# Attention values written to every fourth column of their PSUM bank

## Chip, cores and metric

The kernel runs on one core of one Trainium2 chip. The metric is the device time of one execution in microseconds (us); less is better. The profile and the trace come from one profiled execution of the same program.

## What is computed

A one-layer language model tower over 2048 tokens of width 512: an embedding with a low-rank addition, a causal attention block with 16 heads of width 128, and a mixture of 32 experts of which each token uses 8. The part that the change touches is the attention of one head and the sum over heads. Cut from the reference:

```python
scores = jnp.einsum('bqhd,bkhd->bhqk', q, k) / ATTN_SCALE
scores = jnp.where(causal[None, None], scores, jnp.zeros((), dtype=scores.dtype))
max_v = jnp.max(jnp.abs(scores), axis=-1, keepdims=True)
sgn = jnp.sign(scores)
attn_w = sgn * jnp.exp(sgn * scores - max_v)
attn = attn_w / (jnp.sum(jnp.abs(attn_w), axis=-1, keepdims=True) + 1e-06)
z = jnp.einsum('bkhd,bhqk->bqhd', v, attn)
out = jnp.einsum('bqhd,hdm->bqm', z, W_O) + b_O
```

## The kernel before

The program has four phases, one after the other: embedding (to about 130 us), attention, output projection with the routing of tokens, experts. The change touches the second and the third.

**Attention.** The 2048 queries are 16 tiles of 128 rows, in four groups of four tiles. For a head the tiles run in the order of the groups 0, 1, 3, 2 (`TILES`). Tile i needs i + 1 key tiles. Every operand of a product is kept as a high and a low half in f16, so that each product is three matmuls. One step of the loop (`step`) takes one tile through all engines, as a software pipeline that is written out by hand for each engine; the steps of one head follow each other in the order 0 to 15, and a head's last stages run beside the next head's first ones. In a step:

- TensorE (`step`, L593) makes the scores of tile p (`scores`, L540, three score banks), turns the signed weights of tile p - 3 by transposes (`turn`, L556, two banks `p_turn`), multiplies the values of tile p - 4 (`values`, L571, into `p_z`), and, in 12 of 16 steps, makes one of the 12 pieces of the next head's projections (`project`, L519, one bank `p_proj`). The order in its queue is score 0, turn 0, score 1, turn 1, values 0 and 1, score 2, a quarter of the projection, turn 2, score 3, a quarter, turn 3, values 2 and 3, half of the projection.
- ScalarE takes the absolute value and the sign of the scores (L776, L777), the exponentials (L782), and the high halves of the turned weights (L793).
- VectorE reads the projections (L643 to L653), the low halves of the turned weights (`low_halves`, L692, L700), the maxima and the sums (L667 to L689), and once for each group of four tiles the values (`read_z`, L704).
- GpSimd puts the signs on (L892), adds the rotated halves (L867) and makes low halves (L874, L880, L897).

`values` adds three matmuls of 128 columns for each key tile: `v_hi` and `v_lo` are the weights that are loaded, the turned attention weights are streamed, and the result of tile i goes to the 128 columns from (i % 4) * 128 on of the bank of its group, so that four tiles fill the 512 columns of a bank. There are two such banks, `p_z[0]` and `p_z[1]`.

The inverses of the sums of a group are four columns of 128 (`inv_total`). They go through memory and come back as one row of 512 on all partitions (`inv_row`), in which the inverse of query n of tile j stands at column 4n + j. `read_z` therefore reads `inv_row` with a step of four and `p_z` without a step, and writes `z` without a step. `z` is then split in two halves (L801, L897) and stored (L505).

**Output projection.** For each tile t of 128 tokens `output` (L1113) adds 16 heads times three matmuls of 512 columns; 128 columns of the stored `z` are the weights that are loaded (`zs`), the output weights are streamed. Its own work for tile t is cut into three parts, between which the routing of earlier tiles runs.

Of the kernel before, what the change touches and what calls it, by code (L numbers as in the profile page):

```python
# [10 lines left out]
P = 128  # L11
# [5 lines left out]
ALU = mybir.AluOpType  # L17
# [27 lines left out]
PS = 256.0  # L45
ZS = 64.0
# [4 lines left out]
def wait(eng, sem, n):  # L51

    if isinstance(n, int) and n <= 0:
        return
    eng.wait_ge(sem, n)
# [8 lines left out]
def banks(i):  # L64

    return [(b, min(4, i + 1 - b)) for b in range(0, i + 1, 4)]
# [12 lines left out]
def bank_no(p):  # L79

    return sum(len(banks(i)) for i in TILES[:p])
# [216 lines left out]
def attention_phase(nc, d, x_hi, x_lo, early):  # L298
# [6 lines left out]
    with ExitStack() as ctx:  # L305
# [20 lines left out]
        inv_row = [sb(f"inv_row{i}", [P, 512]) for i in range(2)]  # L326
        wt_hi = [sb(f"wt_hi{i}", [P, NT, P], F16) for i in range(2)]
        wt_lo = [sb(f"wt_lo{i}", [P, NT, P], F16) for i in range(2)]
        z = sb("z", [P, 512])
# [6 lines left out]
        p_z = [ps(f"p_z{i}", [P, 512]) for i in range(2)]  # L336
# [181 lines left out]
        def _(pe):  # L518
# [52 lines left out]
            def values(h, parity, p, quarter):  # L571

                i, q = TILES[p], p // 4
                if quarter >= len(banks(i)):
                    return
                if quarter == 0:
                    if p % 4 == 0:
                        wait(pe, z_read, 4 * h + q - 1)
                    pe.wait_ge(proj_split, NPB * h + 3 * (i // 4) + 3)
                    pe.wait_ge(wt_split, NBK * h + bank_no(p + 1))  # L580
                b0, m = banks(i)[quarter]
                cols = slice(i % 4 * P, (i % 4 + 1) * P)
                for b in range(b0, b0 + m):
                    for x, (vx, wx) in enumerate(((v_hi, wt_hi), (v_hi, wt_lo), (v_lo, wt_hi))):
                        last = pe.matmul(p_z[q % 2][:, cols], vx[parity][:, b, :], wx[p % 2][:, b, :],  # L585
                                         start=(b == 0 and x == 0), stop=(b == i and x == 2))
                if i % 4 == 3 and b == i:
                    last.then_inc(pv_done, 1)
# [4 lines left out]
            def step(h, parity, i, prev):  # L593
                filler = filler_at(h, i, 0, prev)
                fill = lambda quarters: project(filler[0], (parity + filler[1]) % 2, filler[2], quarters) if filler else None
                behind = lagged(h, i, LAG, prev)
                turned = lagged(h, i, LAG + 1, prev)
                score = lambda n: scores(h, parity, i, n) if i < NT else None
                flip = lambda n: turn(behind[0], behind[2], n) if behind else None
                value = lambda n: values(turned[0], (parity + turned[1]) % 2, turned[2], n) if turned else None  # L600
                score(0)
                flip(0)
                score(1)
                flip(1)
                value(0)
                value(1)
                score(2)
                fill((0,))
                flip(2)
                score(3)  # L610
                fill((1,))
                flip(3)
                value(2)
                value(3)
                fill((2, 3))
# [4 lines left out]
        def _(v):  # L620
# [83 lines left out]
            def read_z(h, g):  # L704
                m = 4 * h + g
                v.wait_ge(pv_done, m + 1)
                v.wait_ge(inv_row_in[g % 2], 16 * (2 * h + g // 2 + 1))
                wait(v, z_split, m)
                by_tile = lambda row: row[:, :].rearrange("p (j n) -> p j n", n=P)
                v.scalar_tensor_tensor(by_tile(z), by_tile(p_z[g % 2]), ZS / PS,  # L710
                                       inv_row[g % 2][:, :].rearrange("p (n j) -> p j n", n=P), ALU.mult,
                                       ALU.mult).then_inc(z_read, 1)

            for k in range(NPB):
# [3 lines left out]
            def step(h, parity, i, prev):  # L718
                behind = lagged(h, i, LAG, prev)
                behind = lagged(h, i, LAG, prev)  # L720
                if got := filler_at(h, i, 1, prev):
                    read_projection(got[0], (parity + got[1]) % 2, got[2])
                if got := group_at(h, i, LAG + 3, prev):
                    read_z(got[0], got[2])
                if behind:
                    low_halves(behind[0], behind[2], (0,))
                if behind:
                    low_halves(behind[0], behind[2], (1,))
                if got := lagged(h, i, 2, prev):
                    sum_up(got[0], got[2])  # L730
                if i < NT:
                    maximum_first(h, i)
                if behind:
                    low_halves(behind[0], behind[2], (2,))
                if behind:
                    low_halves(behind[0], behind[2], (3,))
                if i < NT:
                    maximum(h, i)
                if prev is False and WO_AT < i <= WO_AT + H:
                    wo_low(i - WO_AT - 1)  # L740
                if i == SPLIT_AT and prev is True:
                    w_low(h + 1)
# [192 lines left out]
def output_phase(nc, d, wo_hi, wo_lo, route):  # L935
# [3 lines left out]
    with ExitStack() as ctx:  # L939
# [15 lines left out]
        row = [sb(f"row{i}", [P, ROW]) for i in range(3)]  # L955
# [153 lines left out]
        def _(pe):  # L1109
# [1 line left out]
            pe.wait_ge(consts_set, 2)  # L1111

            def output(t, heads):  # L1113
                cols = slice(t % 4 * P, (t % 4 + 1) * P)
                for h in heads:
                    if h == 0:
                        wait(pe, acc_done, t - 1)
                    if t % 4 == 0 and h % PART == 0:
                        pe.wait_ge(zs_in[t // 4 % 2][h // PART], 16 * (t // 8 + 1))
                    for p, (half, w) in enumerate(((0, wo_hi), (0, wo_lo), (1, wo_hi))):  # L1120
                        last = pe.matmul(p_out[t % 2][:, :], zs[t // 4 % 2][:, 2 * h + half, cols], w[:, h, :],
                                         start=(h == 0 and p == 0), stop=(h == H - 1 and p == 2))
                if H - 1 in heads:
                    last.then_inc(out_done, 1)
# [31 lines left out]
            for t in range(NT + 3):  # L1156
                if t < NT:
                    output(t, range(RANK_AT))
                if 0 <= t - 2 < NT:
                    rank(t - 2)  # L1160
                if t < NT:
                    output(t, range(RANK_AT, FIRST))
                if 0 <= t - 1 < NT:
                    turn(t - 1)
                if t >= 3:
                    fill_lists(t - 3)
                if t < NT:
                    output(t, range(FIRST, H))
                if 0 <= t - 1 < NT:
                    logits(t - 1)  # L1170
                if t == NT + 1:
                    pe.wait_ge(summed, NT + 1)
                    pe.matmul(p_plan[0:E, 0:P], taken_sum[:, :], ones[:, :], start=True, stop=True).then_inc(plan_pe, 1)
# [523 lines left out]
```

## Time and profile before

| what | before |
|---|---|
| median of 3 runs | 2852.97 us (2842.52 to 2853.45) |
| profiled execution | 2853.47 us |
| its span | 2851.7 us |

The span is the stretch from the first to the last recorded instruction of the profiled execution; 1.8 us lie around it. Engines are PE (TensorE's matmuls), PEld (its weight loads), DVE (VectorE), ACT (ScalarE), POOL (GpSimd) and SP (SyncE). A granted clock of 1.00 is TensorE's upper level of 2.4 GHz, 0.50 its lower of 1.2 GHz. A matmul's duration in a row is from its start to the end of its last column; matmuls overlap, so what a matmul takes of the engine is read from the distance between two starts, not from its duration.

### The profile page before, as it was taken

What the parts mean: (1) busy time and instruction counts of PE and PEld (TensorE: products, weight loads), DVE (VectorE), ACT (ScalarE), POOL (GpSimd) and SP (SyncE); (2) the same over time, 40 slices, a digit from 0 to 9 for tenths busy, and PEclk for the clock granted to TensorE, in tenths of its full rate; (3) what the DMA queues carried; (4) which work ended last, traced back from release to release, by engine and by line L of the source; (5) the groups of instructions that cost most, each with busy time, mean ns of one, the idle gap of its engine ahead of it and who ended that gap; (6) DMA issues with size and microseconds to landing.
All of it is one profiled execution on the core that took longest, in us unless ns stands there. A gap on an engine that the chain in (4) does not pass through costs nothing. (4 is left out here: it accounts for less than half of the span.)

```text
span 2851.7 us, 71033 instructions
## 1 busy us (share of the span) xinstructions
PE 2467.2 (87%) x23840; PEld 1727.0 (61%) x23840; DVE 2127.3 (75%) x4125; ACT 1813.2 (64%) x3683; POOL 1960.7 (69%) x2074
## 2 busy tenths in 40 slices
PE   7679988988988988888889888669978999999993
PEld 2356666666666666666666666534436767776772
DVE  6279988998998988998998998847774444454552
ACT  1188887887887887887887888820004444444541
POOL 5378888898888888888888888621105655666662
PEclk9889999999999999999999999889989999999996
DMA  5143233232232232222222222353318888888888
GB/s 171 32 120 101 58 86 84 61 91 84 61 91 84 62 90 79 66 89 78 68 87 81 64 88 77 99 198 116 116 39 220 194 197 200 202 184 198 171 193 238
DMA packets 206580, 329.30 MB, mean 115 GB/s; under 512 B 28800, under 2 KB 130048, under 8 KB 199744
## 3 DMA queue, kind: packets, MB, share of 16 engines
q1 hardware_dynamic: 167776, 231.23, 25.9%
q0 software_dynamic: 37632, 91.25, 16.1%
q8 instruction: 155, 2.54, 0.4%
q10 hardware_dynamic: 864, 3.03, 0.3%
q14 instruction: 153, 1.25, 0.1%
HBM read 374.06 MB, written 122.83 MB: 174 GB/s over the span
## 5 line engine op out<-in xcount | busy, mean ns | idle before, releaser
L892 POOL TENSOR_TENSOR a<-a,sign 128x512 f32<-128x512 f32 (+3 forms) x640 | 639.6, 1025 | 189.5 <-ACT a L782 165.7
L700 DVE SCALAR_TENSOR_TENSOR wt_lo<-p_turn,wt_hi 128x512 f16<-128x512 f32 (+3 forms) x640 | 370.9, 606 | 102.5 <-ACT wt_hi L793 96.0
L776 ACT ACTIVATE a<-p_score 128x512 f32<-128x512 f32 (+3 forms) x640 | 364.8, 570 | 109.6 <-PE p_score L552 109.6
L585 PE MATMUL p_z<-wt_hi,v_hi 128*128 128x128 f16 x2176 | 388.6, 221 | 16.3 <-DVE wt_lo L700 16.3
L567 PE MATMUL p_turn<-ident_a,a 128*128 128x128 f32 x2176 | 344.0, 277 | 67.7 <-DVE wt_lo L700 54.3
L1445 POOL DMA_INDIRECT scratch_sum<-y,tok_at x160 | 253.8, 1586 | 216.3 <-ACT y L1514 117.7
L585 PE MATMUL p_z<-wt_lo,v_hi 128*128 128x128 f16 x2176 | 388.6, 221 | 0.0
L585 PE MATMUL p_z<-wt_hi,v_lo 128*128 128x128 f16 x2176 | 388.6, 221 | 0.0
L1475 PE MATMUL p_up<-xd_hi,wd 128*128 128x128 f16 x3840 | 351.2, 223 | 36.8 <-DVE xd_lo L1550 19.4
L567 PEld LDWEIGHTS p_turn<-ident_a,a 128*128 128x128 f32 x2176 | 258.0, 142 | 192.1 <-issue 81.9
L777 ACT ACTIVATE sign<-p_score 128x512 bf16<-128x512 f32 (+3 forms) x640 | 369.2, 577 | 0.0
L793 ACT ACTIVATE wt_hi<-p_turn 128x512 f16<-128x512 f32 (+3 forms) x640 | 357.6, 577 | 16.9 <-PE p_turn L567 14.2
L1475 PE MATMUL p_up<-xd_lo,wd 128*128 128x128 f16 x1920 | 341.5, 223 | 0.0
L1475 PEld LDWEIGHTS p_up<-xd_hi,wd 128*128 128x128 f16 x3840 | 307.7, 100 | 44.7 <-issue 23.3
L689 DVE TENSOR_REDUCE total<-a 128x1 f32<-128x128 f32 (+15 forms) x256 | 326.7, 1276 | 0.3 <-POOL a L892 0.3
L782 ACT ACTIVATE a<-a,bias 128x128 f32<-128x128 f32 (+15 forms) x256 | 324.6, 1268 | 1.3 <-DVE bias L682 1.3
L529 PE MATMUL p_proj<-x_hi,w_hi 128*128 128x512 f16 x512 | 201.3, 393 | 75.0 <-DVE by_sin L653 71.0
L552 PE MATMUL p_score<-k_hi,q_hi 128*128 128x512 f16 (+3 forms) x640 | 224.4, 351 | 35.0 <-ACT sign L777 24.2
L585 PEld LDWEIGHTS p_z<-wt_hi,v_hi 128*128 128x128 f16 x2176 | 214.6, 99 | 37.7 <-issue 29.6
L535 PE MATMUL p_proj<-w_hi,x_hi 128*128 128x128 f16 x1024 | 186.8, 223 | 47.3 <-DVE by_sin L653 46.3
L867 POOL TENSOR_TENSOR by_cos<-by_cos,by_sin 128x512 f32<-128x512 f32 x128 | 162.6, 1270 | 93.3 <-DVE by_sin L653 90.6
L552 PE MATMUL p_score<-k_hi,q_lo 128*128 128x512 f16 (+3 forms) x640 | 224.2, 350 | 0.0
(181 smaller groups left out, 6676.6 us busy)
## 6 DMA issues: line engine op xcount, KB each, us to landing
wd<-scratch_wsplit SPq DMA_DIRECT2D x160, 1280.0 KB
we_in<-in_wexp SPq DMA_DIRECT2D x256, 160.0 KB, 2.7
scratch_wsplit<-we SPq DMA_DIRECT2D x256, 160.0 KB, 2.3
inv_row<-scratch_inv SPq DMA_DIRECT2D x64, 256.0 KB, 3.4
scratch_z<-z_half SPq DMA_DIRECT2D x64, 256.0 KB, 2.0
zs<-scratch_z SPq DMA_DIRECT2D x16, 1024.0 KB, 11.3
w_in<-in_wqkv SPq DMA_DIRECT2D x16, 768.0 KB, 4.3
sum<-scratch_sum SPq DMA_DIRECT2D x8, 1024.0 KB, 10.5
```

The source lines that it names most:

```text
L552: last = pe.matmul(p_score[s][:, 0:m], qx[parity][:, i * P:(i + 1) * P], kx[parity][:, c0:c0 + m], start=(x == 0), stop=(x == 2))
L567: last = pe.transpose(p_turn[s][:, j * P:(j + 1) * P], a[i % 4][:, (b + j) * P:(b + j + 1) * P], ident[:, :])
L585: last = pe.matmul(p_z[q % 2][:, cols], vx[parity][:, b, :], wx[p % 2][:, b, :], start=(b == 0 and x == 0), stop=(b == i and x == 2))
L689: v.tensor_reduce(total[p // 4 % 2][:, i % 4:i % 4 + 1], a[i % 4][:, 0:P * (i + 1)], AX.X, ALU.add, apply_absolute_value=True).then_inc(to ...
L700: v.scalar_tensor_tensor(wt_lo[p % 2][:, b:b + m, :], p_turn[(bank_no(p) + n) % 2][:, 0:m * P].rearrange("p (j n) -> p j n", j=m), PS, wt_ ...
L776: act.activation(a[i % 4][:, c0:c0 + w], p_score[s][:, 0:w], ACT.Abs, scale=SCORE).then_inc(abs_done, 1)
L777: act.activation(sign[i % 4][:, c0:c0 + w], p_score[s][:, 0:w], ACT.Sign).then_inc(sign_done, 1)
L782: act.activation(a[i % 4][:, 0:P * (i + 1)], a[i % 4][:, 0:P * (i + 1)], ACT.Exp, bias=bias[:, i % 4:i % 4 + 1]).then_inc(exp_done, 1)
L793: act.activation(wt_hi[p % 2][:, b:b + m, :], p_turn[(bank_no(p) + n) % 2][:, 0:m * P].rearrange("p (j n) -> p j n", j=m), ACT.Copy, scale ...
L892: pool.tensor_tensor(a[i % 4][:, cols], a[i % 4][:, cols], sign[i % 4][:, cols], ALU.mult).then_inc(signed_done, 1)
L1445: pool.indirect_dma_start(d[f"sum{a}"], at, y[n % G][:, :], None, compute_op=ALU.add).then_inc(added[a], 16)
L1475: last = pe.matmul(p_up[u % 2][:, m * P:(m + 1) * P], we[u][:, half, w], x[u % 2][:, c, :], start=(c == 0 and p == 0), stop=(c == DC - 1 a ...
```

## The change

```diff
@@ values
-                cols = slice(i % 4 * P, (i % 4 + 1) * P)
+                cols = slice(i % 4, 512, 4)
@@ read_z
-                by_tile = lambda row: row[:, :].rearrange("p (j n) -> p j n", n=P)
-                v.scalar_tensor_tensor(by_tile(z), by_tile(p_z[g % 2]), ZS / PS,
-                                       inv_row[g % 2][:, :].rearrange("p (n j) -> p j n", n=P), ALU.mult,
+                v.scalar_tensor_tensor(z[:, :], p_z[g % 2][:, :], ZS / PS, inv_row[g % 2][:, :], ALU.mult,
                                        ALU.mult).then_inc(z_read, 1)
@@ output
-                cols = slice(t % 4 * P, (t % 4 + 1) * P)
+                cols = slice(t % 4, 512, 4)
```

Query n of tile j now stands at column 4n + j of `p_z`, of `z`, of `z_half`, of the stored array and of `zs`. Three access patterns change: the matmuls of `values` write their 128 f32 results to PSUM with a step of four elements (16 bytes); `read_z` reads `p_z` and `inv_row` and writes `z` without a step; and the weight loads of `output` read 128 f16 elements of `zs` with a step of four elements (8 bytes). No instruction, wait or transfer is added, removed or moved.

## Rows read from the trace of the kernel before

**Rows 1.** The page: span, then busy time, share and instructions of each engine.

```profile
span 2851.7 us, 71033 instructions
PE 2467.2 (87%) x23840; PEld 1727.0 (61%) x23840; DVE 2127.3 (75%) x4125; ACT 1813.2 (64%) x3683; POOL 1960.7 (69%) x2074
```

**Rows 2.** Busy time by stretch: stretch, its length, busy us (instructions) of each engine, clock.

```profile
core 0: us, PE busy (x) PEld busy (x) DVE busy (x) ACT busy (x) POOL busy (x), PEclk, DMA share, GB/s
577.00:1662.00 1085.00, 963.57 (x9643) 698.09 (x9641) 981.23 (x1383) 918.08 (x1864) 930.60 (x1054) 1.00 0.27 78
1894.00:2110.00 216.00, 211.47 (x1232) 104.91 (x1232) 152.11 (x594) 14.63 (x45) 28.25 (x31) 0.99 0.34 127
```

**Rows 3.** Line 751 (once a head): the whole span; then 250 to 480 us alone.

```profile
L751 ACT ACTIVATE w_hi<-w_in x15: 1467/1473/1474, 145.0 to 1662.9; 128x1536 f16<-128x1536 f32 x15
...
L751 ACT ACTIVATE w_hi<-w_in x2: 1472/1473/1474, 262.2 to 370.0; 128x1536 f16<-128x1536 f32 x2
```

**Rows 4.** Timeline of PE, steady part: start, length, instruction, how many merged.

```profile
692.68 0.22 PE L585 MATMUL p_z<-wt_hi,v_hi 128*128 128x128 f16 x1
...
693.96 0.22 PE L585 MATMUL p_z<-wt_hi,v_lo 128*128 128x128 f16 x1
...
695.20 0.38 PE L552 MATMUL p_score<-k_hi,q_hi 128*128 128x512 f16 x1
695.42 0.38 PE L552 MATMUL p_score<-k_lo,q_hi 128*128 128x512 f16 x1
695.63 0.38 PE L552 MATMUL p_score<-k_hi,q_lo 128*128 128x512 f16 x1
...
1011.97 1.04 PE L567 MATMUL p_turn<-ident_a,a 128*128 128x128 f32 x8
1012.84 0.22 PE L585 MATMUL p_z<-wt_hi,v_hi 128*128 128x128 f16 x1
```

**Rows 5.** The page's costliest groups: count, busy us, mean ns, idle before.

```profile
L585 PE MATMUL p_z<-wt_hi,v_hi 128*128 128x128 f16 x2176 | 388.6, 221 | 16.3 <-DVE wt_lo L700 16.3
L567 PE MATMUL p_turn<-ident_a,a 128*128 128x128 f32 x2176 | 344.0, 277 | 67.7 <-DVE wt_lo L700 54.3
L529 PE MATMUL p_proj<-x_hi,w_hi 128*128 128x512 f16 x512 | 201.3, 393 | 75.0 <-DVE by_sin L653 71.0
L552 PE MATMUL p_score<-k_hi,q_hi 128*128 128x512 f16 (+3 forms) x640 | 224.4, 351 | 35.0 <-ACT sign L777 24.2
L535 PE MATMUL p_proj<-w_hi,x_hi 128*128 128x128 f16 x1024 | 186.8, 223 | 47.3 <-DVE by_sin L653 46.3
```

**Rows 6.** Whom PE waited for, 577 to 1662 us: us in total, times, longest.

```profile
PE p_proj L529 <- DVE by_sin L653: 42.3, 39, 2.5
PE p_proj L535 <- DVE by_sin L653: 24.2, 23, 1.7
PE p_turn L567 <- DVE wt_lo L700: 22.6, 31, 1.0
PE p_z L585 <- DVE wt_lo L700: 9.2, 34, 0.4
PE p_score L552 <- POOL v_lo L874: 8.9, 5, 2.0
PE p_score L552 <- ACT sign L777: 6.7, 10, 0.7
PE p_turn L567 <- POOL a L892: 6.2, 16, 0.5
```

**Rows 7.** VectorE reading 512 columns: tile z, then tile hid_c; ns min/median/max.

```profile
L710 DVE SCALAR_TENSOR_TENSOR z<-p_z,inv_row x64: 1049/1082/1111, 185.7 to 1878.4; 128x512 f32<-128x512 f32 x64
...
L1205 DVE SCALAR_TENSOR_TENSOR hid_c<-p_out,hid_c x16: 681/683/691, 1906.0 to 2109.0; 128x512 f32<-128x512 f32 x16
```

**Rows 8.** Timeline of PE at the lower clock, then that stretch with its clock.

```profile
162.20 0.31 PE L585 MATMUL p_z<-wt_hi,v_lo 128*128 128x128 f16 x1
162.30 0.31 PE L585 MATMUL p_z<-wt_hi,v_hi 128*128 128x128 f16 x1
162.41 0.31 PE L585 MATMUL p_z<-wt_lo,v_hi 128*128 128x128 f16 x1
162.52 0.31 PE L585 MATMUL p_z<-wt_hi,v_lo 128*128 128x128 f16 x1
...
162.09:163.90 1.81, 1.81 (x9) 1.01 (x10) 1.27 (x3) 1.81 (x5) 1.46 (x2) 0.50 0.87 189
```

**Rows 9.** Output projection, line 1121: weight loads and matmuls, then two starts in its timeline.

```profile
L1121 PEld LDWEIGHTS p_out<-x_hi,zs x512: 95/98/181, 1894.0 to 2105.5; 128*128 128x128 f16 x171
...
1960.17 0.38 PE L1121 MATMUL p_out<-x_hi,zs 128*128 128x512 f16 x1
1960.39 0.38 PE L1121 MATMUL p_out<-x_lo,zs 128*128 128x512 f16 x1
```

## The prediction

> **What bounds the kernel now.** I read the page's busy line first: TensorE has the largest share, 87% of the span, VectorE 75% [rows 1]. These are averages over four phases, so I went to the stretches. The reader is to see there that in the steady part of attention (577 to 1662 us) four engines are nearly full at once: VectorE is busy for 981 of 1085 us (90%), TensorE 964 (89%), GpSimd 931 (86%), ScalarE 918 (85%), at a granted clock of 1.00 [rows 2]. In the output projection TensorE is busy for 211 of 216 us and nobody else is near [rows 2].
>
> Next the length of a head. Line 751 runs once a head; from 262.2 to 1662.9 us there are 13 intervals (15 records, of which the one at 145.0 belongs to the start), so a head takes (1662.9 - 262.2) / 13 = 107.7 us [rows 3].
>
> A busy TensorE says little, since matmuls overlap. What it must issue comes from the distances between starts [rows 4]: 24 matmuls of 128 columns start from 692.68 to 693.96 us, 1.28 / 23 = 55.7 ns each; those of 512 columns start 0.215 us apart; eight f32 transposes take 0.87 us, 109 ns each. The counts are the page's, over 16 heads [rows 5]. Per head: values 3 x 2176 / 16 = 408 at 55.7 ns, 22.7 us; transposes 136 at 109 ns, 14.8 us; query and key projections 3 x 512 / 16 = 96 at 215 ns, 20.6 us; value projections 3 x 1024 / 16 = 192 at 55.7 ns, 10.7 us; scores, 3 x 136 tiles of 128 columns at 215 / 4 = 54 ns, 22.0 us (they are 120 instructions). Together 90.8 us. TensorE is thus the engine with 90.8 us of 107.7, and 16.9 us a head are waits and drains. The list of waits names whom for: in 1085 us, 66.5 us for the reading of the projection bank (lines 529 and 535 on line 653), 31.8 us for the low halves (line 700), 21.8 us for the rest, all told 120.1 us or about 12 us a head [rows 6]. Four fifths of it is waiting for VectorE. So the present pace is set by the interplay of VectorE and TensorE, neither of which is full.
>
> **The change, part by part.**
>
> *read_z.* It now takes 1082 ns for 512 columns [rows 7]. Another instruction of the same kind that reads one PSUM bank and one SBUF row of 512 without a step takes 683 ns [rows 7]. It is the nearest row, so `read_z` becomes about 0.68 us: 0.40 us less, 64 times, 25.5 us in all or 1.6 us a head of VectorE. It stands ahead of `low_halves` in VectorE's queue, for which TensorE waits. If VectorE keeps setting the pace, between nothing and all of the 25.5 us comes out; about 15 us would be my value, the 60% that lies between VectorE being full in most slices and TensorE's waits being partly for others. If TensorE sets the pace, it is worth nothing.
>
> *The matmuls of values.* No TensorE row of the trace writes PSUM with a step, so the price has to be bounded. From below: nothing, 55.7 ns as now. It cannot gain, since the same columns are streamed and a sequential write is the best case. The nearest row for an access to memory with a 16-byte step is `read_z` itself: 1082 against 683 ns, 0.78 ns more for each element against at most 1.33 ns (683 / 512, what is fixed included) [rows 7], which is more than half as much again and, once the fixed part is taken off, not far from a doubling. A doubling for the writer, each column two turns in place of one, is 111 ns. A second row gives nearly the same place from another side: at a granted clock of 0.50 the same matmuls start 107 ns apart ((162.52 - 162.20) / 3) [rows 8], which is what a memory that takes one column for each cycle of 1.2 GHz would allow. I take 107 ns. From above: if elements that lie four apart also take four turns, 4 x 55.7 = 223 ns.
>
> At 107 ns the cost is 408 x 51.3 ns = 20.9 us a head. TensorE then has 90.8 + 20.9 = 111.7 us to issue in each head, more than the 107.7 us that a head takes now, and more than VectorE's busy time of 97.4 us a head (981.23 / 1085 x 107.7) less 1.6. So TensorE becomes the bound, whatever the rest does. What remains of its 16.9 us of waits and drains decides the size. Bound below: none remains, 111.7 us a head, 4.0 us more. Bound above: all remains, 20.9 us more. The waits for VectorE (98.3 of the 120.1 us) shrink, as VectorE has over 20 us of slack in a longer head. They don't vanish: a step needs turned weights that pass ScalarE and VectorE before the same two banks can be turned into again, the projection bank is single, and the added work is uneven over the steps (tile 0 has 3 matmuls of values, tile 15 has 48), while the waits also fall in light steps. I take half, 8.4 us, so 120.1 us a head, 12.4 us more; times 16 heads 198 us.
>
> The Trainium skill speaks against this change, in "PSUM — Partial Sum Buffer", section "Specifications (TRN2)": PSUM has lines of 8 bytes, two f32 values, and any pattern that isn't contiguous slows matmuls significantly. By that rule the writes would pay; the rows named above hold only the analogy on VectorE and no matmul with a step, so no row here confirms it yet. Read as two turns where there was one access for two columns, it would give the sum above.
>
> *The weight loads of the output projection.* There are 768, of 98 ns, under matmuls of 512 columns that start 215 ns apart [rows 9]. The loads run ahead beside the matmul before them. At twice 98 ns, 196 ns, they stay hidden; only beyond 215 ns do they set the pace. I take nothing. The bound above is four turns for each element, 392 ns: 768 x (392 - 215) = 136 us. No gain is possible, since what is hidden already costs nothing. If the loads were longer but hidden, next in line is nothing new.
>
> *What does not move.* The transfers of `inv_row`, `z` and `zs` keep their sizes and places; ScalarE's and GpSimd's halves of z read and write the same 512 contiguous columns. No wait is added. Where a matmul takes longer, what is queued behind it on TensorE are the next scores (ScalarE waits for those) and the next projection piece (VectorE waits for that); their waits grow and have no price of their own, since TensorE is the bound.
>
> Sum, against the profiled execution of 2853.5 us, which is at the median of 2853.0: 2853.5 + 198 + 0 = 3051 us, I say 3050. With the bounds of the waits: 4.0 x 16 = 64 us gives 2918, 20.9 x 16 = 334 us gives 3188; with 111 ns for the matmul and all waits kept, 3216.
>
> **The rivals.**
>
> *The step costs the writes nothing.* For it: the trace shows a penalty for a step only on a read by VectorE, and TensorE's path into PSUM is another one. Against it: 128 columns in 55.7 ns are 2.3 columns in a ns, where VectorE's 512 in 683 ns are 0.75, so it has most to lose from a lost pairing. Then TensorE keeps its 90.8 us and VectorE's saving counts: about 2853.5 - 15 = 2838 us, between 2828 and 2853. This is the case that ends on the other side; it decides at any price of the write under 51.3 x 15 / 198, some 4 ns a matmul.
>
> *The step costs four turns.* For it: sixteen bytes may fall on the same part of a bank each time. Against it: VectorE's step of the same size costs less than two. TensorE would have 408 x 223 ns = 91 us for values, 159 us a head, and hardly a wait, say 3 us: 162, so 54.4 x 16 = 870 us more, 3724 us.
>
> *The loads surface.* If writes are free and loads take more than 215 ns, up to 136 us more less the 15: up to 2974 us. Against it: they have over twice their duration as cover.
>
> **How the numbers follow.** Writes at about twice: 66%. Writes free and loads hidden: 20%. Four turns: 10%. Loads that surface: 4%. My doubt about the first is not the arithmetic but that it hangs on a row of another engine. The range 2830 to 3200 us takes in the first case with nearly all of its bounds and most of the second, 84% of the chance; the four-turn case is left out. The likeliest case's own range is 2918 to 3200. A difference of 0.5%, 14 us, is about what a measurement of this kernel can tell. The free case is faster by more than that in a bit over half, 12%, and within it in 8%; a small price on loads or writes gives another 1%. Slower takes the other 79%.
>
> **What would show it.** Starts of values matmuls at a clock of 1.00: about 107 ns apart and a median duration near 219 + 51 = 270 ns if writes pay, 55.7 and 219 if not, 223 apart for four turns. At a clock of 0.50 they should stay at 107 ns apart. `read_z`: 683 ns. The interval of line 751: 120 us, TensorE's waits for line 653 less than half of 6.6 us a head, and the busy share of VectorE down near 80%. Matmuls of line 1121 still 215 ns apart and the output stretch within 2 us of its 216 us. Unchanged starts in `values` would make the prediction wrong at its main step; an interval near 112 or 129 us only at the size of the waits.

## The result and the profile after

| what | before | after |
|---|---|---|
| median | 2847.74 us (2838.84 to 2853.45, 4 runs) | 2986.30 us (2982.30 to 3001.05, 4 runs) |
| ratio to before | | 1.0499, 95% interval 1.045 to 1.0548 |
| span of the profiled execution | 2851.7 us | 2984.4 us |

The change makes the kernel slower by 139 us, 5.0%. Forecast were 3050 us and a range of 2830 to 3200.

The page of the kernel after has, in the order span and then busy time, share and instructions of each engine (its counterpart is [rows 1]):

```profile
span 2984.4 us, 71033 instructions
PE 2755.8 (92%) x23840; PEld 2081.1 (70%) x23840; DVE 2126.3 (71%) x4125; ACT 1822.7 (61%) x3683; POOL 1945.3 (65%) x2074
```

The counts are the same to the last instruction. TensorE's busy time has grown by 289 us while the span grew by 133 us, so by these shares more than half of what TensorE does longer is paid from time in which it stood still. VectorE's busy time is the same to 1 us, although `read_z` took 25 us less; its other instructions make it up, line 700 with 376.4 us for 370.9 among them.

By stretches (columns as in [rows 2]); the first is the steady part of attention, the second the output projection, each to be set beside its row there:

```profile
577.00:1662.00 1085.00, 1060.04 (x8842) 846.51 (x8841) 899.65 (x1268) 847.25 (x1706) 838.11 (x959) 1.00 0.24 71
...
2030.60:2246.50 215.90, 211.91 (x1228) 115.59 (x1228) 150.78 (x588) 14.63 (x45) 28.38 (x31) 0.99 0.33 127
```

TensorE is now busy for 1060 of 1085 us, 98%, and all the others have dropped: VectorE from 90% to 83%, ScalarE from 85% to 78%, GpSimd from 86% to 77%. The output projection is as long as it was, 216 us. The loss lies in attention alone.

The instruction that runs once a head (line 749 here), first over the whole span, then between 250 and 400 us; it answers to [rows 3]:

```profile
L749 ACT ACTIVATE w_hi<-w_in x15: 1467/1472/1472, 144.4 to 1789.1; 128x1536 f16<-128x1536 f32 x15
...
L749 ACT ACTIVATE w_hi<-w_in x2: 1472/1472/1472, 268.8 to 385.1; 128x1536 f16<-128x1536 f32 x2
```

A head takes (1789.1 - 268.8) / 13 = 116.9 us in place of 107.7, 9.2 us more.

The timeline of TensorE in a run of values matmuls at a granted clock of 1.00, then the first ones of the kernel at a granted clock of 0.50 with the row of that stretch; they answer to [rows 4] and [rows 8]:

```profile
707.66 0.32 PE L585 MATMUL p_z<-wt_hi,v_hi 128*128 128x128 f16 x1
...
709.19 0.31 PE L585 MATMUL p_z<-wt_hi,v_lo 128*128 128x128 f16 x1
...
159.86 0.50 PE L585 MATMUL p_z<-wt_hi,v_lo 128*128 128x128 f16 x1
160.07 0.50 PE L585 MATMUL p_z<-wt_hi,v_hi 128*128 128x128 f16 x1
160.28 0.50 PE L585 MATMUL p_z<-wt_lo,v_hi 128*128 128x128 f16 x1
160.50 0.50 PE L585 MATMUL p_z<-wt_hi,v_lo 128*128 128x128 f16 x1
...
159.64:160.70 1.06, 1.06 (x6) 1.06 (x6) 1.02 (x3) 1.05 (x4) 0.73 (x1) 0.50 0.72 211
```

Between 707.66 and 709.19 us lie 14 intervals, 109 ns each, where they were 55.7. At the lower clock they start 213 ns apart, where they were 107. The price of the step is a doubling at both clocks. Over the whole attention the median duration of these matmuls is 314 ns, where it was 219.

`read_z`, the loads of the output projection, and whom TensorE still waits for from 577 to 1662 us (they answer to [rows 7], [rows 9] and [rows 6]):

```profile
L709 DVE SCALAR_TENSOR_TENSOR z<-p_z,inv_row x64: 678/692/693, 183.6 to 2015.1; 128x512 f32<-128x512 f32 x64
...
L1119 PEld LDWEIGHTS p_out<-x_hi,zs x512: 111/113/181, 2030.7 to 2243.7; 128*128 128x128 f16 x171
...
PE p_proj L529 <- DVE by_sin L653: 12.5, 9, 1.4
PE p_score L552 <- issue: 5.8, 5, 1.4
PE p_z L585 <- DVE wt_lo L700: 3.4, 9, 0.4
PE p_turn L567 <- DVE wt_lo L700: 1.8, 9, 0.2
PE p_turn L567 <- POOL a L890: 1.4, 9, 0.2
```

The waits fell from 120.1 to 24.9 us in 1085 us, that is from 11.9 to 2.7 us a head, and those for VectorE from 98.3 to 17.7.

### The profile page after: what moved, and what is told of

Its sections match the earlier page's. It is cut to its first block and busy times, and to the rows that moved or that the text cites. A ratio compares the mean times of both kernels' runs of the same rounds, so it can differ in the third digit from the quotient of the medians.

```text
span 2984.4 us, 71033 instructions
## 1 busy us (share of the span) xinstructions
PE 2755.8 (92%) x23840; PEld 2081.1 (70%) x23840; DVE 2126.3 (71%) x4125; ACT 1822.7 (61%) x3683; POOL 1945.3 (65%) x2074
## 5 line engine op out<-in xcount | busy, mean ns | idle before, releaser
L585 PE MATMUL p_z<-wt_lo,v_hi 128*128 128x128 f16 x2176 | 684.8, 315 | 0.0
L585 PE MATMUL p_z<-wt_hi,v_lo 128*128 128x128 f16 x2176 | 684.6, 315 | 0.0
L585 PE MATMUL p_z<-wt_hi,v_hi 128*128 128x128 f16 x2176 | 669.3, 308 | 7.2 <-DVE wt_lo L700 7.2
L700 DVE SCALAR_TENSOR_TENSOR wt_lo<-p_turn,wt_hi 128x512 f16<-128x512 f32 (+3 forms) x640 | 376.4, 607 | 187.7 <-ACT wt_hi L791 181.7
L567 PEld LDWEIGHTS p_turn<-ident_a,a 128*128 128x128 f32 x2176 | 264.7, 142 | 117.8 <-issue 20.3
L585 PEld LDWEIGHTS p_z<-wt_hi,v_hi 128*128 128x128 f16 x2176 | 287.8, 132 | 23.1 <-issue 17.1
L585 PEld LDWEIGHTS p_z<-wt_hi,v_lo 128*128 128x128 f16 x2176 | 303.2, 139 | 0.0
L585 PEld LDWEIGHTS p_z<-wt_lo,v_hi 128*128 128x128 f16 x2176 | 287.7, 132 | 6.8
L552 PE MATMUL p_score<-k_hi,q_hi 128*128 128x512 f16 (+3 forms) x640 | 232.3, 363 | 17.8 <-ACT sign L775 10.7
```

The costliest lines, as they stand in the source:

```text
L552: last = pe.matmul(p_score[s][:, 0:m], qx[parity][:, i * P:(i + 1) * P], kx[parity][:, c0:c0 + m], start=(x == 0), stop=(x == 2))
L567: last = pe.transpose(p_turn[s][:, j * P:(j + 1) * P], a[i % 4][:, (b + j) * P:(b + j + 1) * P], ident[:, :])
L700: v.scalar_tensor_tensor(wt_lo[p % 2][:, b:b + m, :], p_turn[(bank_no(p) + n) % 2][:, 0:m * P].rearrange("p (j n) -> p j n", j=m), PS, wt_ ...
```

## The experiments

The theory: the write with a step takes TensorE twice as long, TensorE's queue becomes the bound, and the rest of the change neither costs nor saves anything there. The rivals: the loads carry a part; VectorE's saving still counts; the price depends on how far the elements lie apart, or on any pattern that isn't one run. The diffs below are cut (`...`) and are against the kernel before; in each run `read_z` reads `p_z` in the layout in which `values` writes it, and the output projection loads `z` as `read_z` leaves it.

### The writes alone, and the loads alone

```diff
+                cols = slice(i % 4, 512, 4)
...
+                every_fourth = lambda row: row[:, :].rearrange("p (n j) -> p j n", n=P)
+                v.scalar_tensor_tensor(z[:, :].rearrange("p (j n) -> p j n", n=P), every_fourth(p_z[g % 2]), ZS / PS,
+                                       every_fourth(inv_row[g % 2]), ALU.mult,
```

> Only the matmuls of values write with a step of four; read_z keeps its reading of the inverses with a step, now also reads p_z with one, and hands z on tile by tile, so the output projection loads as before. If the writes alone make the whole loss and VectorE's 0.39 us per read_z are worth nothing while TensorE is the bound, this kernel takes the time of the changed one, 2980 to 2995 us (ratio to the kernel before 1.045 to 1.055), with matmuls 109 ns apart and about 117 us for a head. If VectorE's saving were worth its full 25 us beside the slower TensorE, it would take about 3010 us. If a good part of the loss came from the weight loads, it would lie clearly under the changed kernel's time.

Measured: 2989.61 us, ratio 1.0494 (1.0458 to 1.0529). In its trace `read_z` and the instruction once a head read, in the same form as above:

```profile
L710 DVE SCALAR_TENSOR_TENSOR z<-p_z,inv_row x64: 1050/1076/1097, 185.9 to 2019.2; 128x512 f32<-128x512 f32 x64
...
L751 ACT ACTIVATE w_hi<-w_in x15: 1467/1472/1473, 145.9 to 1793.1; 128x1536 f16<-128x1536 f32 x15
...
L751 ACT ACTIVATE w_hi<-w_in x2: 1472/1472/1473, 271.6 to 387.9; 128x1536 f16<-128x1536 f32 x2
```

A head takes (1793.1 - 271.6) / 13 = 117.0 us. The write is the whole loss, and VectorE's 0.38 us per `read_z` are worth nothing that shows beside it. Their full 25 us would have made a ratio of 1.059, outside the interval; the ratios alone would not show a part under about 15 us, but a head that is longer by 0.1 us makes under 2 us in 16. There is a second reading in the first row: `read_z` now takes `p_z` with a step of 16 bytes as well as `inv_row`, and needs 1076 ns where it needed 1082 [rows 7]. So what cost VectorE its 0.4 us was the step in SBUF. The same step in PSUM adds nothing to it here, where it could hide behind the other; that it is also free by itself is shown further down, where the transposes are read with a step.

The other kernel leaves the values as they were, and writes `z` interleaved:

```diff
-                v.scalar_tensor_tensor(by_tile(z), by_tile(p_z[g % 2]), ZS / PS,
+                v.scalar_tensor_tensor(z[:, :].rearrange("p (n j) -> p j n", n=P), by_tile(p_z[g % 2]), ZS / PS,
...
-                cols = slice(t % 4 * P, (t % 4 + 1) * P)
+                cols = slice(t % 4, 512, 4)
```

> Only z is kept interleaved: values write tile by tile as before, read_z writes z with a step of four, and the output projection loads its columns with a step of four. If the loads are hidden, they take 113 ns in place of 98, the matmuls over them still start 215 ns apart, the stretch of the output projection stays at 216 us, and the total moves only by what read_z takes more for writing with a step (1.08 us to perhaps 1.1 to 1.6 us, 64 times), 0 to 30 us. If the loads had a price of their own, that stretch would be longer.

Measured: 2855.09 us, ratio 1.0022 (0.9998 to 1.0046). The loads' median is 113 ns as in the changed kernel, against 98 before, and the matmuls over them keep their median of 379 ns. The loads are hidden.

### Which patterns cost: a step of two, aligned pairs, pairs at odd columns

```diff
+                cols = slice(i % 4 // 2 * 256 + i % 2, (i % 4 // 2 + 1) * 256, 2)
```

> Tiles lie two by two, so values write with a step of two in place of four; read_z is split in two instructions. Theory of the lost neighbour (two adjacent f32 columns are taken together, any step loses that): starts 109 ns apart, the same as with a step of four, and about 2985 us. Rival, cost by distance (elements that lie further apart fall on the same part of the bank): a step of two costs less than one of four, 56 to 85 ns apart, and under 2920 us.

```diff
+            runs = lambda row: row[:, :].rearrange("p (m j l) -> p m j l", j=4, l=2)
...
-                        last = pe.matmul(p_z[q % 2][:, cols], vx[parity][:, b, :], wx[p % 2][:, b, :],
+                        last = pe.matmul(runs(p_z[q % 2])[:, :, j4, :], vx[parity][:, b, :], wx[p % 2][:, b, :],
```

> Values write in runs of two adjacent columns, eight columns from run to run; the same 16-byte to 32-byte reach as the changed kernel, but each column has its neighbour. Theory of the lost neighbour: starts 56 ns apart as with no step. Rival, any access pattern that is not one run costs the doubling: 109 ns apart. read_z is four instructions of 128 columns here, about 4 x 0.3 us or more, so the total says little: with 56 ns it is 2850 to 2880 us, with 109 ns about 2990 us.

```diff
+            def places(row, j):
+                if j < 2:
+                    by_four = row[:, 1:257].rearrange("p (m k) -> p m k", k=4)
+                    return [(0, P, by_four[:, :, 2 * j:2 * j + 2])]
+                if j == 2:
+                    return [(0, P, row[:, 257:385])]
+                return [(0, P - 1, row[:, 385:512]), (P - 1, P, row[:, 0:1])]
```

> Tiles 0 and 1 of a group are written in pairs of adjacent columns, four columns from pair to pair, but every pair begins at an odd column; tile 2 is one run that begins at an odd column; tile 3 is one run of 127 from an odd column and its last query goes to column 0 by matmuls of its own. Theory that the two columns must share an aligned place of 8 bytes: the odd pairs start 109 ns apart like single columns, the long odd run stays at 56 ns. Rival, adjacency alone counts: all at 56 ns. Times in total are not comparable (matmuls are added and read_z is five instructions).

The matmuls of values, by tile (count, minimum, median and maximum duration in ns), first with a step of two, then in pairs of columns of which the first is even:

```profile
L585 PE MATMUL p_z<-wt_hi,v_lo x2176: 314/314/502, 155.2 to 2017.1; 128*128 128x128 f16 x198
```

```profile
L587 PE MATMUL p_z<-wt_hi,v_lo x2176: 217/219/315, 154.5 to 1890.3; 128*128 128x128 f16 x198
```

The starts, again first with a step of two and then in pairs:

```profile
708.09 0.31 PE L585 MATMUL p_z<-wt_lo,v_hi 128*128 128x128 f16 x1
...
708.97 0.31 PE L585 MATMUL p_z<-wt_hi,v_hi 128*128 128x128 f16 x1
```

```profile
692.71 0.22 PE L587 MATMUL p_z<-wt_hi,v_hi 128*128 128x128 f16 x1
...
692.99 0.22 PE L587 MATMUL p_z<-wt_hi,v_lo 128*128 128x128 f16 x1
```

With a step of two the median duration is that of the changed kernel, 314 ns, the starts are 0.88 us / 8 = 110 ns apart, and the kernel takes 2991.9 us in one run: a step of two costs what a step of four does. In pairs, with eight columns from pair to pair, the duration is the old one, 219 ns, and so are the starts, 0.28 us / 5 = 56 ns, though the pattern reaches over the same four-tile bank; 2862.6 us in one run, with `read_z` split into four instructions of 378 ns, 0.43 us more than its one instruction before.

At odd columns, in the timeline of TensorE: a tile in pairs, then tile 10, one run from an odd column:

```profile
593.94 0.31 PE L594 MATMUL p_z<-wt_lo,v_hi 128*128 128x128 f16 x1
...
596.35 0.31 PE L594 MATMUL p_z<-wt_hi,v_lo 128*128 128x128 f16 x1
...
601.66 0.22 PE L594 MATMUL p_z<-wt_hi,v_hi 128*128 128x128 f16 x1
...
602.96 0.22 PE L594 MATMUL p_z<-wt_hi,v_lo 128*128 128x128 f16 x1
```

The odd pairs start 2.41 us / 22 = 110 ns apart, the long run 1.30 us / 23 = 56.5 ns. The total, 2938.4 us in one run, says little, as this kernel has matmuls of a single column beside them and a `read_z` of five instructions. Adjacency alone does not help: by these runs two columns are taken together where the first of them is an even column, that is where they fill an aligned place of 8 bytes. A long run from an odd column loses this at its ends alone. One difference beside the odd column remains: these pairs lie four columns apart and the even ones eight, and no run has even pairs four columns apart; that a step of two and one of four cost the same speaks against the distance. The Trainium skill says in "Advanced Engine Details and Errata", section "PSUM Cachelines", that PSUM has lines of 8 bytes, two f32 values, and that every two consecutive elements should be contiguous; taken together the two agree with the three kernels, the second without the first does not, as the odd pairs are contiguous two by two. The stronger wording beside it, that any pattern that is not contiguous slows matmuls, is not what the pairs show: theirs is not contiguous and costs nothing.

### The f32 transposes with a step

```diff
-                    last = pe.transpose(p_turn[s][:, j * P:(j + 1) * P], a[i % 4][:, (b + j) * P:(b + j + 1) * P],
+                    last = pe.transpose(p_turn[s][:, j:m * P:m], a[i % 4][:, (b + j) * P:(b + j + 1) * P],
```

> Values as before; here the f32 transposes write p_turn with a step of the number of tiles in the bank (up to four), and ScalarE and VectorE read it so. A transpose takes 109 ns for 128 columns already, as long as a stepped matmul of values. If the step makes a write take two array cycles per column and the f32 transpose takes two per column anyway, its starts stay 109 ns apart and only the readers may get slower. Rival, the step doubles whatever the instruction takes: 218 ns apart, 15 us more a head on TensorE and over 100 us more in all.

Both readers (lines 700 and 793) take the columns of `p_turn` with the same step. The timeline of TensorE, then the transposes and their readers from 577 to 1662 us by shape:

```profile
1007.62 1.04 PE L567 MATMUL p_turn<-ident_a,a 128*128 128x128 f32 x8
1008.49 0.22 PE L585 MATMUL p_z<-wt_hi,v_hi 128*128 128x128 f16 x1
...
L700 DVE SCALAR_TENSOR_TENSOR wt_lo<-p_turn,wt_hi 128x512 f16<-128x512 f32 x283 | 187.4, 686 | 50.8 <-ACT wt_hi L793 47.7
L793 ACT ACTIVATE wt_hi<-p_turn 128x512 f16<-128x512 f32 x283 | 175.3, 637 | 1.9
```

Eight transposes take 0.87 us as before [rows 4], 109 ns each, and 686 ns for VectorE's reading stand against 687 in the kernel before, 637 ns for ScalarE's against 636. 2841.4 us in one run, no slower than before. So the step does not double whatever an instruction takes. That fits a floor of two array cycles per column, which an f32 transpose needs anyway; that a transpose is free of the price for another reason is not excluded, as no run has another matmul of this length with a step.

### Half of the dose

Steps of four only in the groups of bank `p_z[1]` (the diff), then only in those of `p_z[0]`; each has 68 of the 136 key tiles of a head.

```diff
-                cols = slice(i % 4 * P, (i % 4 + 1) * P)
+                cols = slice(i % 4, 512, 4) if q % 2 else slice(i % 4 * P, (i % 4 + 1) * P)
```

> Half of the dose: only the groups of bank p_z[1], which have 68 of the 136 key tiles of a head, are written, read and loaded with a step of four. TensorE gets 204 x 53 ns = 10.9 us more a head to issue, 101.6 us in all, still under the 107.7 us of a head before. Theory that the loss is TensorE becoming the bound while its waits shrink: the first half of the dose is mostly paid from the waits, so it costs clearly less than half of the 139 us, 20 to 55 us, and the second half the rest. Rival, every matmul's delay goes straight into the time: 65 to 75 us, half of the loss.

> The other half of the dose: only the groups of bank p_z[0] (tiles 0 to 3 and 12 to 15, again 68 of 136 key tiles) are written, read and loaded with a step of four. If TensorE's added time is paid or absorbed where it falls, this half costs what the first half left of the whole, about 139 - 57 = 82 us. If only the total on TensorE counts, it costs what the first half did, 57 us, and the two do not add up to the whole.

Measured: 2910.92 us for the first, ratio 1.0200 (1.0162 to 1.0238), and 2917.78 us for the second, ratio 1.0231 (1.0196 to 1.0266). Against the 1.0499 of the whole they add up to 1.0431, with intervals of 0.004 to 0.005 on each: they add up within what the runs can tell. Of the two numbers expected of the second half, 82 us lies outside its interval, 56 to 76 us, and 57 us just inside it. The instruction once a head, first kernel, then second:

```profile
L755 ACT ACTIVATE w_hi<-w_in x15: 1466/1472/1473, 146.0 to 1727.0; 128x1536 f16<-128x1536 f32 x15
...
L755 ACT ACTIVATE w_hi<-w_in x2: 1472/1472/1473, 263.6 to 373.3; 128x1536 f16<-128x1536 f32 x2
```

```profile
L755 ACT ACTIVATE w_hi<-w_in x15: 1467/1472/1473, 138.7 to 1727.3; 128x1536 f16<-128x1536 f32 x15
...
L755 ACT ACTIVATE w_hi<-w_in x2: 1472/1472/1472, 261.3 to 374.3; 128x1536 f16<-128x1536 f32 x2
```

Heads of (1727.0 - 263.6) / 13 = 112.57 and (1727.3 - 261.3) / 13 = 112.77 us, against 107.75 before [rows 3], the first at a granted clock of 0.98 from 577 to 1662 us, the second at 1.00. Half of the added issue, 10.8 us a head, costs 4.8 and 5.0 us; the whole, 21.7 us, costs 9.2. So 42 to 46% of what is added is paid, from the first half on. The rest goes into waits: in the same 1085 us TensorE's come to 60.6 and 75.0 us with half of the dose, between 120.1 without it and 24.9 with the whole. My own theory had the first half cost clearly less than half, because TensorE would still be under 107.7 us of issue; the 57 us by the ratio lie between its 20 to 55 and the 65 to 75 of its rival, with an interval of 46 to 68 us that touches both. But the two halves cost about the same, and neither is near nothing: no threshold shows at the length of a head. That in a pipeline of four engines at 85 to 90% some steps are TensorE's already and others not, so that an added matmul is paid or absorbed where it falls, is a reading that fits and that no run shows.

### VectorE's saving by itself

```diff
-                sp.dma_start(d["inv"][g % 2:g % 2 + 1, :].rearrange("a (p j) -> (a p) j", p=P), inv_total[:, :]).then_inc(
+                sp.dma_start(d["inv"][g % 2:g % 2 + 1, :].rearrange("a (j p) -> (a p) j", p=P), inv_total[:, :], allow_slow_non_contiguous=True).then_inc(
```

> Only VectorE's side: the inverses are stored tile by tile (the transfer now has 512 pieces of 4 bytes in place of 128 of 16), so inv_row, p_z and z are all read and written without a step, and values and the output projection stay as before. read_z takes 0.69 us in place of 1.08, 64 times, 25 us of VectorE. If VectorE and TensorE share the bound before, part of it comes out, 5 to 25 us faster (2826 to 2846 us). Rival, the saving hides behind other waits or the smaller pieces of the transfer give it back: within 5 us of before. If the transfer lands late enough to be waited for, slower.

Measured: 2942.69 us, ratio 1.0307 (1.0266 to 1.0347), slower, in the third way that was named. `read_z` does take 692 ns. The transfers of tile `inv_total` and `inv_row` on the queue of SyncE, in the kernel before and then in this one, and VectorE's longest wait in this one from 577 to 1662 us:

```profile
L469 SPq DMA_DIRECT2D scratch_inv<-inv_total x64: 326/382/2195, 169.7 to 1871.0; - x64
L476 SPq DMA_DIRECT2D inv_row<-scratch_inv x64: 320/373/606, 173.8 to 1875.0; - x64
...
L469 SPq DMA_DIRECT2D scratch_inv<-inv_total x64: 386/391/1490, 168.2 to 1959.3; - x64
L476 SPq DMA_DIRECT2D inv_row<-scratch_inv x64: 319/332/2827, 178.5 to 1969.1; - x64
...
DVE z L709 <- DMA inv_row<-scratch_inv: 53.5, 10, 6.1
```

The first transfer back is issued 178.5 - 168.2 = 10.3 us after the first one out, where it was 173.8 - 169.7 = 4.1 us. VectorE waits for `inv_row` up to 6.1 us at a time, ahead of everything in its queue, and 81.5 us in all over the span, about the loss of 88 us by the ratio; before, these waits came to 1.2 us. The layout costs more in the transfer than it saved in the instruction.

### The version that beats both

Together the runs say where a step is free: in reading PSUM, and in the loads of the output projection, which stay hidden. It costs where VectorE reads single f32 elements from SBUF, and where TensorE writes single ones to PSUM. So `values` stay tile by tile, `inv_row` and `z` stay interleaved, and only `p_z` is read across:

```diff
+                v.scalar_tensor_tensor(z[:, :].rearrange("p (n j) -> p n j", n=P),
+                                       p_z[g % 2][:, :].rearrange("p (j n) -> p n j", n=P), ZS / PS,
+                                       inv_row[g % 2][:, :].rearrange("p (n j) -> p n j", n=P), ALU.mult,
+                                       ALU.mult).then_inc(z_read, 1)
...
-                cols = slice(t % 4 * P, (t % 4 + 1) * P)
+                cols = slice(t % 4, 512, 4)
```

> The change without its write: values write tile by tile as before the change, inv_row and z stay interleaved and are read and written without a step, p_z alone is read with a step (512 bytes from tile to tile, four elements a run), and the output projection loads with a step of four. The runs before this one showed that VectorE's and ScalarE's reading of PSUM with a step costs nothing (1076 against 1082 ns, 686 against 687) and that the loads stay hidden. Theory: read_z takes about 0.69 us, matmuls of values stay 56 ns apart, and the 25 us of VectorE come out in part: 5 to 20 us faster than before. Rival, VectorE's time was not what set the pace: within 4 us of before. If reading across the bank costs VectorE after all, read_z stays near 1.08 us and nothing is gained.

Measured: 2843.51 us against 2854.22, ratio 0.9961 (0.9940 to 0.9981), 11 us faster than the kernel before and 143 us than the changed one.

```profile
L709 DVE SCALAR_TENSOR_TENSOR z<-p_z,inv_row x64: 677/692/693, 179.1 to 1868.8; 128x512 f32<-128x512 f32 x64
...
L585 PE MATMUL p_z<-wt_hi,v_lo x2176: 217/219/315, 148.9 to 1865.7; 128*128 128x128 f16 x198
```

`read_z` takes 692 ns and the matmuls have their old duration. Of the 25 us that VectorE gives back, 64 x (1082 - 692) ns, 11 us come out in the time; the interval of the ratio runs from 5 to 17 us.

## Why the prediction was right in direction and place, and wrong in one size and one reason

*The bound before.* TensorE and VectorE in interplay, neither full, was right: relieving VectorE of 1.6 us a head gives 11 us in all, loading TensorE with 21.7 us a head costs 139 us; neither is worth its full size.

*read_z.* 0.68 us was forecast, 0.692 measured, and worth nothing beside the slower matmuls, as the kernel with the writes alone shows. As its worth where TensorE keeps its pace I had 15 us of 25; it was 11.

*The matmuls of values.* I took 107 ns out of a range from 55.7 to 223; it is 109. The size came out, but neither of the two rows that it was read from supports it, so that it did was partly luck. The row of VectorE was of another memory: `read_z` paid for its step in SBUF. The row of the lower clock was misread: I had read 107 ns as what a memory with one column for each cycle of 1.2 GHz allows, and said that at a granted clock of 0.50 the distance would stay at 107 ns. It is 213 ns there. At both levels that is twice the distance without a step: a second cycle of the array's own clock for each column. The median duration, which I had put at 270 ns, is 314: it grew by 95 ns where the starts moved by 53 apart, so a duration is no measure of the price.

*The waits of TensorE.* This is the step that failed, a term of the sum that was mis-sized. TensorE had 16.9 us a head of waits and drains, and I kept half, 8.4 us. Measured: a head takes 116.9 us, of which 90.8 + 408 x 53.3 ns = 112.5 us are issue, so 4.4 us remained. The waits for VectorE, which I had expected to shrink but to leave their floor, fell to under a fifth, from 98.3 to 17.7 us in 1085 us. The excess of 4.0 us a head, 16 times, is 64 us, as much as the whole miss. Two small ones beside it cancel: the issue grew by 21.7 us a head and not 20.9, 13 us more in all, and 16 times the 9.2 us of a steady head are 147 us where the span grew by 133, so the heads outside the steady part must have grown less. Looking back, the releasers pointed to it: four fifths of them were for VectorE, and VectorE was to have 20 us of slack.

*The output projection.* Loads of 113 ns in place of 98, hidden; the stretch stayed at 216 us. Right, and the rival in which the loads surface has fallen, as have that of a free step and that of four turns (a step of two costs what a step of four does).

*The chance of the free case* (20%) hung on the doubt whether a row of VectorE says anything of TensorE's writes. It said the right size by luck, through another memory: VectorE pays for a step in SBUF and not in PSUM. Two rows of this kernel could not have told that apart.

## What to carry to other kernels

A layout that makes one cheap instruction cheaper is paid wherever else the operand passes; count all the instructions that touch it, not only the one that is relieved: here 64 readings of 0.39 us against 6528 writings of 53 ns. Write matmul results to PSUM in runs of at least two columns that begin at an even one, and put the step where the result is read out. In this pipeline, where four engines are 85 to 90% busy, a bit under half of what was added to TensorE came out in the time, and 11 of the 25 us that were taken from VectorE; take that as a first guess for such a pipeline, not as a rule.

## What the runs showed that was not expected

- An f16 matmul that writes single f32 columns takes two array cycles per column at both clocks: 109 ns for 128 columns at a granted clock of 1.00 and 213 ns at 0.50.
- A pair of columns helps where its first column is even. Matmuls that write pairs from odd columns on start 110 ns apart, from even ones on 56.
- Reading PSUM with a step is free for VectorE: 1076 against 1082 ns with a step of 16 bytes, and 692 ns with 512 bytes from element to element, where an unstepped read takes 683 to 692.
- In SBUF single f32 elements 16 bytes apart cost VectorE 0.4 us in 512, but runs of two at the same pitch cost nothing that shows. With a step of two for the tiles `read_z` is two instructions of 256 columns that read `inv_row` in such runs; below it another instruction of the kernel before, of 256 columns without a step:

```profile
L711 DVE SCALAR_TENSOR_TENSOR z<-p_z,inv_row x128: 409/415/426, 184.8 to 2017.8; 128x256 f32<-128x256 f32 x128
```

```profile
L700 DVE SCALAR_TENSOR_TENSOR wt_lo<-p_turn,wt_hi 128x256 f16<-128x256 f32 x64 | 26.8, 419 | 14.6 <-ACT wt_hi L793 13.9
```

  415 ns stand against 419. Twice 415 ns are 830 ns, with a second fixed part, against 1082 for the whole row in single elements.
- The f16 loads with a step of 8 bytes took 113 ns in place of 98, 15% more; with a step of 4 bytes (the kernel with a step of two) they took 98.
